# Gram products in 32-column quarters of the PE array, with the transposes of a tile ahead of its products

### Which function is being tuned?

```python
emb = sparse_features.reshape(16384, 26, 128)
gram = jnp.einsum('bfd,bgd->bfg', emb, emb)
interactions = gram[:, _IU, _JU]        # upper triangle, without the diagonal
return jnp.concatenate([sparse_features, interactions, dense_features], axis=1)
```

### What was edited?

A product is now of one sample: 32 stationary by 25 moving columns, 128 products in a tile in place of 32. Its result goes to the 32 PSUM partitions of its quarter. The four samples that shared one product now have four, one after the other, each in another quarter. A tile's results fill two banks, and ScalarE moves each bank in one instruction over 128 partitions. The PSUM buffers alternate from tile to tile. TensorE first does all 26 transposes of the next tile, and then the two halves of this tile's products.

```diff
-            def products(g, u, c):
+            def products(g, u, h):
                 emb = emb_t[u % 2]
-                if c == 0:
+                if h == 0:
                     for b in range(2):
                         pe.wait_ge(gathered[b], START + (g * SLOTS + (u + 1)) * (TC // 2))
-                pe.wait_ge(gram_moved[c % 2], START + (g * SLOTS + u) * (GC // 2) + c // 2)
-                for j in range(GCHUNK):
-                    q = c * GCHUNK + j
-                    n = NQUAD * NL
-                    at = gram_ps[c % 2][:, j // PER_BANK, (j % PER_BANK) * n:(j % PER_BANK + 1) * n]
-                    last = nc.tensor.matmul(at, emb[:, q, :, :].rearrange("d i f -> d (i f)"), emb[:, q, :, 0:NL], start=True, stop=True)
+                pe.wait_ge(gram_moved[u % 2], START + earlier(g, u) * HALVES + h)
+                for j in range(PER_BANK):
+                    q = h * PER_BANK + j
+                    for i in range(NQUAD):
+                        at = gram_ps[u % 2][i * QUAD:(i + 1) * QUAD, h, j * NL:(j + 1) * NL]
+                        last = nc.tensor.matmul(at, emb[:, q, i, :], emb[:, q, i, 0:NL], start=True, stop=True)
                 last.then_inc(gram_done[u % 2], 1)
 
             def group(g, last):
                 for u in range(SLOTS):
-                    for c in range(max(TC, GC)):
-                        if c < TC and not (last and u == SLOTS - 1):
+                    if not (last and u == SLOTS - 1):
+                        for c in range(TC):
                             turn(g, u + 1, c)
-                        if c < GC:
-                            products(g, u, c)
+                    for h in range(HALVES):
+                        products(g, u, h)
...
             def turn_blocks(g, u):
-                for b in range(2):
-                    dve.wait_ge(gram_moved[b], START + (g * SLOTS + (u + 1)) * (GC // 2))
+                dve.wait_ge(gram_moved[u % 2], START + 1 + (earlier(g, u) + 1) * HALVES)
...
-                    for c in range(GC):
-                        act.wait_ge(gram_done[u % 2], START + earlier(g, u) * GC + (c + 1))
-                        if c == 0:
+                    for h in range(HALVES):
+                        act.wait_ge(gram_done[u % 2], START + earlier(g, u) * HALVES + (h + 1))
+                        if h == 0:
                             act.wait_ge(gram_read[u % 2], START + earlier(g, u))
-                        for i in range(NQUAD):
-                            part = slice(i * QUAD, (i + 1) * QUAD)
-                            src = gram_ps[c % 2][part, :, 0:PER_BANK * NQUAD * NL].rearrange(
-                                "g b (q i f) -> g b q i f", q=PER_BANK, i=NQUAD)[:, :, :, i, :]
-                            dst = gram[u % 2][part, :, c * GCHUNK:(c + 1) * GCHUNK].rearrange(
-                                "g f (b q) -> g b q f", b=2)
-                            last = nc.scalar.copy(dst, src)
-                        last.then_inc(gram_moved[c % 2], 1)
+                        src = gram_ps[u % 2][:, h, 0:PER_BANK * NL].rearrange("g (q f) -> g q f", q=PER_BANK)
+                        dst = gram[u % 2][:, :, h * PER_BANK:(h + 1) * PER_BANK].rearrange("g f q -> g q f")
+                        nc.scalar.copy(dst, src).then_inc(gram_moved[u % 2], 1)
```

More of the change, by code:

```diff
@@ L29 @@
 TCHUNK = 8
-GCHUNK = 8
 BANK = 512
@@ L47, in interactions_kernel @@
     tchunks = [(f, min(TCHUNK, NF - f)) for f in range(0, NF, TCHUNK)]
[L48 to L51, removed]
+    TC = len(tchunks)
+    HALVES = 2
+    PER_BANK = QUAD // HALVES
+    assert TC % 2 == 0 and PER_BANK * NL <= BANK
     sparse_t = sparse.rearrange("(t p) n -> t p n", p=P)
@@ L183, in gather @@
                 if c == 0:
-                    dve.wait_ge(gram_done[u % 2], START + earlier(g, u) * GC)
+                    dve.wait_ge(gram_done[u % 2], START + earlier(g, u) * HALVES)
                 dve.wait_ge(turned, (g * SLOTS + u) * TC + (c + 1))
@@ L217, in _ @@
             for i in range(2):
-                act.sem_inc(gram_moved[i], START)
+                act.sem_inc(gram_moved[i], START + 1)
             with act.Fori(0, groups) as g:
                 for u in range(SLOTS):
-                    for c in range(GC):
-                        act.wait_ge(gram_done[u % 2], START + earlier(g, u) * GC + (c + 1))
-                        if c == 0:
+                    for h in range(HALVES):
+                        act.wait_ge(gram_done[u % 2], START + earlier(g, u) * HALVES + (h + 1))
+                        if h == 0:
                             act.wait_ge(gram_read[u % 2], START + earlier(g, u))
-                        for i in range(NQUAD):
-                            part = slice(i * QUAD, (i + 1) * QUAD)
-                            src = gram_ps[c % 2][part, :, 0:PER_BANK * NQUAD * NL].rearrange(
-                                "g b (q i f) -> g b q i f", q=PER_BANK, i=NQUAD)[:, :, :, i, :]
-                            dst = gram[u % 2][part, :, c * GCHUNK:(c + 1) * GCHUNK].rearrange(
-                                "g f (b q) -> g b q f", b=2)
-                            last = nc.scalar.copy(dst, src)
-                        last.then_inc(gram_moved[c % 2], 1)
+                        src = gram_ps[u % 2][:, h, 0:PER_BANK * NL].rearrange("g (q f) -> g q f", q=PER_BANK)
+                        dst = gram[u % 2][:, :, h * PER_BANK:(h + 1) * PER_BANK].rearrange("g f q -> g q f")
+                        nc.scalar.copy(dst, src).then_inc(gram_moved[u % 2], 1)
         @block.gpsimd
```

### What did one profiled run look like?

The page is one execution under the profiler, slowest core; times in us unless marked ns, Lnnn a source line. Parts: engine busy times, 40 slices in busy tenths (PEclk is TensorE's granted clock), DMA queues, the critical chain, the costliest instruction groups (busy, mean ns, idle before and its releaser), DMA issues.

```text
span 1301.8 us, 31898 instructions
## 1 busy us (share of the span) xinstructions
PE 1275.4 (98%) x11520; PEld 1269.9 (98%) x11520; DVE 629.1 (48%) x642; ACT 1048.4 (81%) x2064; POOL 438.8 (34%) x3206
## 2 busy tenths in 40 slices
PE   7999999999999999999999999999999999999994
PEld 7999999999999999999999999999999999999994
DVE  4445545544544454455445445544554455455441
ACT  4888888888888888888888888888888888888884
POOL 1333333333333343333333333333333333333333
PEclk9999999999999999999999999999999999999997
DMA  9799999999999999999999999999999999999965
GB/s 394 291 356 377 359 354 382 364 374 359 363 372 365 369 366 367 366 360 375 365 367 364 361 383 353 376 364 351 380 361 376 358 366 369 365 371 364 371 259 189
DMA packets 53520, 466.13 MB, mean 358 GB/s; under 512 B 4352, under 2 KB 20736, under 8 KB 20736
## 3 DMA queue, kind: packets, MB, share of 16 engines
q1 hardware_dynamic: 53504, 465.91, 93.5%
HBM read 226.49 MB, written 247.79 MB: 364 GB/s over the span
## 4 chain that ended last, share of the span: by engine, by line
PE 97%; DMA 1%; ACT 1%; POOL 0%; DVE 0%; issue 0%; ACTq 0%; POOLq 0%; DVEq 0%
PE gram_ps L156 69%; PE turned_ps L141 28%; DMA row_buf<-sparse_dram 1%; ACT gram L232 1%; POOL row_buf L252 0%; DVE emb_t L187 0%; DVE gram_rows L195 0%; ACTq L58 0%; POOLq L58 0%; ACTq L219 0%; DVEq L194 0%; POOLq L249 0%
## 5 line engine op out<-in xcount | busy, mean ns | idle before, releaser
L232 ACT COPY gram<-gram_ps 32x200 f32<-32x200 f32 x2048 | 1027.9, 502 | 211.7 <-PE gram_ps L156 188.6
L156 PE MATMUL gram_ps<-emb_t 128*128 128x100 f32 x8192 | 989.5, 272 | 0.4 <-ACT gram L232 0.4
L156 PEld LDWEIGHTS gram_ps<-emb_t 128*128 128x128 f32 x8192 | 954.8, 192 | 5.3 <-ACT gram L232 4.1
L252 POOL COPY row_buf<-gram_rows 128x25 f32<-128x25 f32 (+24 forms) x3200 | 438.1, 202 | 850.1 <-DVE gram_rows L195 850.1
L187 DVE COPY emb_t<-turned_ps 128x1024 f32<-128x1024 f32 (+1 forms) x512 | 507.8, 1011 | 196.8 <-PE turned_ps L141 196.8
L141 PE MATMUL turned_ps<-ident,row_buf 128*128 128x128 f32 x3328 | 448.2, 273 | 8.9 <-DMA row_buf<-sparse_dram 7.9
L141 PEld LDWEIGHTS turned_ps<-ident,row_buf 128*128 128x128 f32 x3328 | 382.1, 145 | 9.2 <-issue 7.8
L195 DVE STREAM_TRANSPOSE gram_rows<-gram 128x800 f32<-128x800 f32 x128 | 129.5, 1012 | 460.6 <-ACT gram L232 460.6
L232 ACT ACT_TABLE_LOAD x16 | 20.5, 1283 | 26.6 <-PE gram_ps L156 26.6
L207 DVE MEMSET emb_t<- 128x768 f32 x2 | 1.4, 698 | 1.3 <-PEq L265 1.2
L242 POOL TENSOR_SCALAR_AFFINE_SELECT ident<-ident 128x128 f32<-128x128 f32 x1 | 0.3, 293 | 1.8 <-DVE emb_t L207 1.8
## 6 DMA issues: line engine op xcount, KB each, us to landing
out_dram<-row_buf SPq DMA_DIRECT2D x128, 1826.5 KB, 6.8
row_buf<-sparse_dram SPq DMA_DIRECT2D x128, 1664.0 KB, 10.4
out_dram<-dense_dram SPq DMA_DIRECT2D x16, 512.0 KB, 13.0
```

Of the source, the lines that this page charges most:

```text
L156: last = nc.tensor.matmul(at, emb[:, q, :, :].rearrange("d i f -> d (i f)"), emb[:, q, :, 0:NL], start=True, stop=True)
L232: last = nc.scalar.copy(dst, src)
L252: last = nc.gpsimd.tensor_copy(row_buf[:, u, at:at + NL - f], gram_rows[u % 2][:, f, f + 1:NF])
```

### What were the times without the change?

| | before |
|---|---|
| median time of 3 runs | 1303.47 us |
| span of the profiled execution | 1301.8 us |
| TensorE busy | 1275.4 us (98%) |
| ScalarE busy | 1048.4 us (81%) |
| VectorE busy | 629.1 us (48%) |
| GpSimd busy | 438.8 us (34%) |
| DMA queue 1, share of 16 engines | 93.5% |
| HBM read and written | 364 GB/s over the span |
| granted TensorE clock, 600 to 800 us | 1.00 |

### What did the forecast say?

TensorE was taken to bind, busy 98%, with DMA close behind. Products 7.04 us plus 4.8 us for the order made 11.8 us a tile, times 128 = 1510 us, less the ends: 1500 us; range 1235 to 1950 us.

### What happened to the run time?

The edit cost 42.4% of the run time.

The changed kernel takes 1856.24 us (median of 4 runs, 1848.48 to 1863.26), the kernel before 1303.49 us beside it: ratio 1.424, 95% interval 1.4201 to 1.4279. The forecast of slower held; the time is 356 us over the 1500 us given, inside the range, and the loss of 553 us is nearly three times the 197 us forecast.

What follows compares the result with a forecast made beforehand.

Steps and rivals of the forecast that it cites:

- The forecast of slower: Whole kernel: slower than before, at 1500 us, with chance 0.63; faster had 0.33, within 0.2% had 0.04.
- the time of the products on TensorE: TensorE, each tile: 256 small product records take 7.04 us, the same as before, so nothing gained.
- The size of a product record: TensorE products: cost follows columns, so a record falls from 110 ns to 27.5 ns.
- strongest way to a faster kernel: TensorE products: quarters work side by side, 14 ns a record, 8.3 us a tile, DMA binding at about 1245 us.
- estimated floor of 1217: DMA queue 1: fills 93.5% of sixteen engines' span, about 0.935 x 1302 = 1217 us.
- its own sum: TensorE, each tile: 7.04 us of products plus 4.8 us after they end, 11.8 us.
- The range's far side: TensorE products: a floor per instruction, 40 ns a record, 10.2 + 4.8 us a tile, 1920 us.
- The cost of the order: TensorE after a tile's products: transposes with waits for VectorE's gathers take 4.8 us in place of 2.86.
- ScalarE's move: ScalarE after the last products: the move that VectorE's block transpose waits for takes 0.8 us.
- fewer moves take nothing off the chain: ScalarE: moves (1027.9 us) have room, so two in place of sixteen take nothing off the chain by themselves.

### Why the prediction had the direction right and the size wrong

The forecast was 1500 us, the measured time 1856.2 us, against 1303.5 us before.

**The step that failed is the time of the products on TensorE.** The prediction gave them 7.04 us a tile, with records priced by their columns, and put the supply of their instructions at nothing. With the loading of code out of the way they took 2.40 us a tile; in the changed kernel the chain has 3.0 us a tile of products and 6.3 us a tile of waiting for code.

**The main cause, which the prediction didn't have: loading code.** The products became four times as many instructions, so TensorE's loop body of 8 tiles grew from 1440 to 4512 instructions and was loaded anew on each pass: 11 instruction packets before, 301 after. A packet is one transfer of about 256 instructions. It holds products for 1.3 to 2 us, and in a stretch of products the next came 3.1 to 8.2 us after the one before, 5.4 us in the mean. The chain has 43%, 801 of 1846.6 us, of "issue", idle time that nothing in the profile releases. Two kernels with the same work that differ in the length of this body alone took 1243 us (2 tiles, 1128 instructions, 8 packets) and 1844 us (8 tiles, 4512 instructions, 301 packets). The profile before showed half of this: 11 packets are 2816 instructions, where TensorE executed 23,040, so its body was kept from pass to pass. It did not show how long a body can be and still be kept, and the prediction didn't count one pass after the change.

**Which bodies were loaded anew, and when that cost time.** Bodies of 1128 and 1440 instructions added no packets, bodies of 4320 and 4512 did, at 16.4 KB each; nothing between was run. The Trainium skill, "Runtime: NRT & Kernel Launch", section "Instruction fetch mechanics", gives TensorE room for 2048 instructions, refilled in blocks of 16 KiB or 256 instructions. The runs agree.

The kernel before, with its body written out over 24 tiles, paused for about 6 us at each of its four jumps back, and took 1334.9 us in place of 1303.3. The same section of the Trainium skill has it that a jump to a target outside the current window of two pages forces a fetch before work goes on. The four pauses agree. The size of the window doesn't: the kernel before jumps back over 1440 instructions, more than five blocks of 256, without loading them anew (11 packets in all). The measurement decides.

Within a pass the kernel with the body of 24 tiles lost next to nothing, with 14 us of work in a packet, while the changed kernel stopped again and again, with 1.3 to 2 us. The same section of the Trainium skill calls the cost of crossing a block mostly hidden: the first agrees, the second doesn't, and the measurement decides.

**The size of a product record was wrong.** The prediction scaled 110 ns by the columns to 27.5 ns a record, 7.04 us a tile as before. Measured without the code in the way, at a granted clock of 1.00: 256 records in 2.40 us, 9.4 ns each. The prediction's strongest way to a faster kernel was that quarters work side by side, at 14 ns a record and 1245 us in all. With a short body 1242.9 us were measured, with the data queue filling 93.9% of sixteen engines, close to the estimated floor of 1217. No run put the same small products into one quarter, so how much of the 9.4 ns comes from quarters side by side, and how much from the smaller product by itself, stays open. So the step that failed has two errors of opposite sign: products 4.6 us a tile too long, waits for code of 801/128 = 6.3 us a tile missing. By its own sum with the right record, 2.4 + 4.8 us a tile, the prediction would have said faster; that it had the direction right was luck.

The Trainium skill, "TensorEngine Tiling (Array Packing)", section "Key Properties", has different tiles load weights and multiply in parallel; the 9.4 ns are in line with that, but don't show it alone. Section "Instruction Overhead" of the same page of the Trainium skill has about 60 cycles of overhead for each matmul. 9.4 ns at 2.4 GHz are 23 cycles a record with its weight load, 45 for the two records of a product, so in four quarters the 60 aren't paid one after the other.

**The range's far side was a guess of the wrong thing.** The prediction's way to a much slower kernel was a floor of 40 ns for every record, 1920 us. A record took 9.4 ns at full clock and 16 ns at the lower one (127 in 2.03 us). That the measured 1856 us lie near 1920 is chance.

**The cost of the order was sized about right, and bore less of the loss.** The prediction had 4.8 us a tile for 26 transposes and the waits for VectorE's gathers, with 0.8 us for ScalarE's move, which took 0.85. With the body of 2 tiles a tile took 5.03 us for it, and with the body of 8 tiles and a tenth of the data 4.68. With the short body the kernel is bound by data transfers all the same. In the changed kernel's chain the sum is the same 4.8 us a tile, but not its parts: 3.9 of transposes, partly at the lower clock, and 0.9 of gathers. There, putting the alternation back took 155 us off (1700.9 us), so about 155 of the 553 us hang on the order while code is being loaded. About 400 us stayed with the alternation.

**The parts don't act alone.** The new order on the kernel before, with its sixteen moves a tile, took 1948.8 us, more than the whole change: in one tile the moves took 8.2 us after the first products, and VectorE's block transpose and its gathers, which the next transposes wait for, came behind them. The prediction was right that fewer moves take nothing off the chain of the kernel before, and didn't see that the order needs them.

**The clock is a consequence.** Behind an idle stretch of 6.02 us the granted clock of the changed kernel is 0.50, the lower level of 1.2 GHz: 127 product records took 2.03 us, where at full clock 226 took 2.13. On the chain transposes went from 366 to 502 us with the same 3328 records. With the body of 2 tiles the mean clock was 0.865 and the kernel faster than before, so the clock adds to the cost of the waits and doesn't start it.

**Open.** A kernel with a short body that transposes the rows just loaded wasn't tried; the 1243 us are of one in which TensorE doesn't wait for loads. What limits a packet when most of the data traffic is away (3.6 us in the mean) stays open, and so does where between 1440 and 4320 instructions a body stops staying.

### What carries over to other kernels?

Before instructions are made shorter and more numerous, count those in one pass of the engine's loop and look at the packets of the instruction queue: a body that stays shows almost none. If it won't stay, the engine needs as much work in 256 instructions as a packet takes to come under the kernel's own traffic, here 3 to 8 us; so cut the loop to fewer tiles first. A profile whose chain says "issue" is waiting for code when the instruction packets are many as well, and the engine stops in the middle of work that waits for nobody. "Issue" by itself doesn't say so: the kernel before with the new order alone had 17% of it with 11 packets, and about 230 of its 332 us were time of ScalarE's moves and of VectorE's block transposes.

### What did the runs show of the hardware that was not expected?

- A float32 product record of 32 by 25 columns, four quarters in turn, took 9.4 ns with its weight load (256 in 2.40 us, granted clock 1.00), where 128 by 100 columns took 110 ns: less than a tenth for a quarter of the columns each way.
- Loading code anew cost next to nothing within a pass for 128 x 110 ns of work a packet (99 packets, four pauses, all at jumps back), and 43% of the chain for 1.3 to 2 us of work a packet. Instruction packets took 1.1% of the sixteen DMA engines' time in the changed kernel: their share says nothing of what they cost.
- Cutting data from 66.8% to 10.2% of the DMA engines' time halved TensorE's idle time put down to issue (761.5 to 380.7 us) and took the mean interval between packets from 5.3 to 3.6 us, and no more.
